# Tails of two-layer blocks: the first rows' sums turned by VectorE and placed by Pool, the others through row halves of TensorE

## The diff under test

`doubles` lists seven blocks: 1, 3, 4, 6 and 7 of pass 0 and the two put-off blocks of pass 1 (places 2 and 5 of that pass). These are the blocks with two layers but for block 0. Their tails had two 64-row matmuls for each of four tiles, one of them a product with the identity that turned the layer 0 sums. Now ScalarE saves the sums of layer 1 (or 2) in two copies, even tiles to the low partitions and odd tiles to the high ones, and TensorE weighs them with four matmuls, as it did already for most blocks of pass 1. The sums of layer 0 go by another way: ScalarE copies their 64 rows to SBUF, VectorE transposes them (in squares of 32x32), and Pool puts the squares in place with eight copies; VectorE reads the row terms' input from there and not from PSUM. PSUM's bank is free when both are saved (`wait_bank`).

```diff
@@ -47,7 +48,7 @@
           (1, 2, 0, UC), (1, 3, 0, UC))
 
 
-WEIGHTS = (("w1i", P, D), ("iw2", P, D), ("i2", P, D), ("w1s", P, D), ("w2s", P, D), ("we1", P, EV), ("we2", P, EV), ("b2", P, D), ("b_in", P, D),
+WEIGHTS = (("i2", P, D), ("w1s", P, D), ("w2s", P, D), ("we1", P, EV), ("we2", P, EV), ("b2", P, D), ("b_in", P, D),
            ("dN", P, 32), ("whid", P, HID), ("gbias", P, GATES), ("wg", D, 2 * D), ("a2", D, 2), ("wn", D, G3))
 
 
@@ -153,11 +154,14 @@
         half_d = sb("half_d", [P, IT])
         tally4 = sb("tally4", [P, 4, BLK], BF16)
         tally = sb("tally", [P, NB, BLK], BF16)
+
+        first_sums, first_squares = saved[:, 1, :], saved[:, 3, :]
+        first_rows = saved[:, 2, IT // 2 * P:].rearrange("p (t d) -> p t d", d=D)
         ones_bf = sb("ones_bf", [P, 1], BF16)
         ident = sb("ident", [P, P])
         ones = sb("ones", [P, 1])
         W = sb("W", [P, wwidth])
-        w1i_sb, iw2_sb, i2_sb, w1s_sb, w2s_sb, we1_sb, we2_sb, b2_sb, b_in_sb, dN, whid_sb, gbias_sb, wg_sb, a2_sb, wn_sb = (
+        i2_sb, w1s_sb, w2s_sb, we1_sb, we2_sb, b2_sb, b_in_sb, dN, whid_sb, gbias_sb, wg_sb, a2_sb, wn_sb = (
             W[0:parts, lo:hi] for parts, lo, hi in wcols.values())
         v2_sb = sb("v2_sb", [P, G3])
         eps_sb = sb("eps_sb", [P, 1])
...
@@ -269,6 +277,13 @@
 
         added = [i for i in range(NB - 1) if blocks[1][i] not in PUT_OFF]
 
+
+        doubles = [(0, i) for i in range(1, NB) if i not in PUT_OFF] + [(1, i) for i in range(NB) if blocks[1][i] in PUT_OFF]
+
+        def halves_of(p):
+
+            return (LOW, HIGH) if p == 0 else (HIGH, LOW)
+
         def tail_by_parity():
 
             return PS[:, 0:2, 0:IT // 2 * D].rearrange("p h (k d) -> p k h d", d=D)
@@ -339,6 +354,23 @@
                 pool.wait_ge(out_ready, hi)
                 pool.dma_start(out[:, lo:hi, :], X[:, lo:hi, :]).then_inc(stored, 16)
 
+            def place_first(p, i):
+
+                n = doubles.index((p, i))
+                pool.wait_ge(first_turned, n + 1)
+                if n > 0:
+                    pool.wait_ge(first_taken, n)
+                lo = halves_of(p)[1].start
+                for c in range(D // S):
+                    for q in range(P // S):
+                        src = first_squares[lo + c * S:lo + (c + 1) * S, :].rearrange("p (t q d) -> p t q d", q=P // S, d=S)
+                        pool.drain()
+                        ins = nc.gpsimd.tensor_copy(first_rows[q * S:(q + 1) * S, :, c * S:(c + 1) * S], src[:, :, q, :])
+                ins.then_inc(first_placed, 1)
+
+            for p, i in doubles:
+                place_first(p, i)
+            pool.drain()
             clear_diag(0)
             for b in range(NB):
                 if b + 1 < NB:
@@ -358,17 +390,23 @@
                 else:
                     pe.wait_ge(acc_saved, p * NB + i + 1)
 
+            def wait_bank(p, i):
+
+                wait_sums_out(p, i)
+                if (p, i) in doubles:
+                    pe.wait_ge(first_saved, doubles.index((p, i)) + 1)
+
             def tail12(p, i):
 
 
                 b = blocks[p][i]
                 wait_sums_out(p, i)
                 pe.wait_ge(tail_taken, p * NB + i)
-                if p == 1 and i in added:
+                if p == 1 and i in added or (p, i) in doubles:
                     for it in range(IT):
                         half = (LOW, HIGH)[it % 2]
-                        ins = pe.matmul(tail_by_parity()[:, it // 2, it % 2, :], folded_sums(0)[half, it // 2, :], w2s_sb[half, :],
-                                        start=True, stop=True)
+                        ins = pe.matmul(tail_by_parity()[:, it // 2, it % 2, :], folded_sums(0)[half, it // 2, :],
+                                        (w1s_sb, w2s_sb)[p][half, :], start=True, stop=True)
                     ins.then_inc(tail_ready, 1)
                     return
                 for it in range(IT):
@@ -376,12 +414,8 @@
                     if p == 0 and b == 0:
                         pe.matmul(first_tail(p)[:, it, :], saved[:, 0, cols], i2_sb, start=True, stop=True)
                         ins = pe.matmul(second_tail(p)[:, it, :], saved[:, 1, cols], w1s_sb, start=True, stop=True)
-                    elif (b in PUT_OFF) == (p == 0):
+                    else:
                         ins = pe.matmul(second_tail(p)[:, it, :], saved[:, 0, cols], (w1s_sb, w2s_sb)[p], start=True, stop=True)
-                    else:
-                        for half, into in ((LOW, (second_tail, first_tail)[p](p)), (HIGH, (first_tail, second_tail)[p](p))):
-                            ins = pe.matmul(into[:, it, :], saved[half, 0, cols], (w1i_sb, iw2_sb)[p][half, :],
-                                            start=True, stop=True)
                 ins.then_inc(tail_ready, 1)
 
             def sum_counts():
@@ -450,7 +484,7 @@
                     _, b, u, _ = uses[n]
                     wait_unit(pe, n)
                     if b >= 3 and u == 0:
-                        pe.wait_ge(acc_saved, b - 1)
+                        wait_bank(0, b - 2)
                     if b in PUT_OFF:
                         ins = sweep(4 + b % 2, H1, n, u == 0, u == UN - 1)
                     else:
@@ -468,7 +502,7 @@
                     i, j = divmod(k, UN)
                     wait_unit(pe, n)
                     if j == 0:
-                        wait_sums_out(*((1, i - 2) if i >= 2 else (0, NB + i - 2)))
+                        wait_bank(*((1, i - 2) if i >= 2 else (0, NB + i - 2)))
                     if b in PUT_OFF:
                         wide_sweep(4 + i % 2, 2, n, j == 0, j == UN - 1).then_inc(used, 1)
                     else:
@@ -711,6 +745,14 @@
                     nc.scalar.copy(saved[:, 0:2, :], PS[:, 6:8, :]).then_inc(acc_saved, 1)
                 elif p == 1 and i in added:
                     cross(0, 4 + i % 2, acc_saved)
+                elif (p, i) in doubles:
+                    n = doubles.index((p, i))
+                    new, first = halves_of(p)
+                    nc.scalar.copy(folded_sums(0)[LOW], by_tile_parity(4 + i % 2)[new, 0])
+                    nc.scalar.copy(folded_sums(0)[HIGH], by_tile_parity(4 + i % 2)[new, 1]).then_inc(acc_saved, 1)
+                    if n > 0:
+                        act.wait_ge(first_turned, n)
+                    nc.scalar.copy(first_sums[first, :], PS[first, 4 + i % 2, :]).then_inc(first_saved, 1)
                 else:
                     nc.scalar.copy(saved[:, 0, :], PS[:, 4 + i % 2, :]).then_inc(acc_saved, 1)
 
@@ -936,10 +978,22 @@
             def norms_before(p, i):
                 return len(NORMS) + p * NB + i
 
-            def row_terms(p, t):
-
-                dve.drain()
-                dve.tensor_tensor(wrow, first_tail(p), H0[:, t, :], ALU.mult).then_inc(tail_taken, 1)
+            def turn_first(p, i):
+                n = doubles.index((p, i))
+                first = halves_of(p)[1]
+                dve.wait_ge(first_saved, n + 1)
+                if n > 0:
+                    dve.wait_ge(first_placed, n)
+                dve.transpose(first_squares[first, :], first_sums[first, :]).then_inc(first_turned, 1)
+
+            def row_terms(p, i, t):
+
+                dve.drain()
+                if (p, i) in doubles:
+                    dve.wait_ge(first_placed, doubles.index((p, i)) + 1)
+                    dve.tensor_tensor(wrow, first_rows, H0[:, t, :], ALU.mult).then_inc(first_taken, 1)
+                else:
+                    dve.tensor_tensor(wrow, first_tail(p), H0[:, t, :], ALU.mult).then_inc(tail_taken, 1)
                 dve.drain()
                 dve.tensor_reduce(row_term[:, 0, :], wrow, AX_X, ALU.add)
                 dve.drain()
@@ -949,29 +1003,36 @@
 
             def tail1(b):
                 t = slice(b * IT, (b + 1) * IT)
+                if (0, b) in doubles:
+                    turn_first(0, b)
                 dve.wait_ge(tail_ready, b + 1)
-                ins = dve.tensor_tensor(X[:, t, :], X[:, t, :], second_tail(0), ALU.add)
-                if b in PUT_OFF:
+                if (0, b) in doubles:
+                    rows = X[:, t, :].rearrange("p (k h) d -> p k h d", h=2)
+                    ins = dve.tensor_tensor(rows, rows, tail_by_parity(), ALU.add)
+                else:
+                    ins = dve.tensor_tensor(X[:, t, :], X[:, t, :], second_tail(0), ALU.add)
+                if b > 0:
                     ins.then_inc(tail_taken, 1)
                 dve.drain()
                 norm_a(X[:, t, :], IT)
                 norm_b(H2[:, t, :], IT, norms_before(0, b)).then_inc(rows_ready, 1)
                 dve.tensor_tensor(X[:, t, :], X[:, t, :], b2_sb.rearrange("p (o d) -> p o d", o=1).to_broadcast([P, IT, D]), ALU.add)
                 if b not in PUT_OFF:
-                    row_terms(0, t)
+                    row_terms(0, b, t)
 
             def tail2(i):
                 b = blocks[1][i]
                 t = slice(b * IT, (b + 1) * IT)
```

(17 more changed lines are left out.)

## The program it belongs to

```python
h = relu(layernorm(x))      # H0
x = x + 1.0 - 0.1 * h - 0.01 * sum(h * (adj @ h), axis=1)           # layer 0, its row terms
h = relu(layernorm(x))      # H1
x = x + (adj @ h) @ weight                                          # layer 1
h = relu(layernorm(x))      # H2
x = x + adj @ (h @ W) + b                                           # layer 2
h = relu(layernorm(x))      # H3
x = x + layer3(h, adj)      # graph attention and two GRU cells, by the signs of adj
```

## The kernel as it stood

| | us |
|---|---|
| three runs | 572.71, 574.40, 574.49 (median 574.40) |
| the profiled execution: time, span | 574.41, 572.4 |
| TensorE busy | 560.0 (98%) |
| VectorE busy | 398.7 (70%) |
| ScalarE busy | 223.5 (39%) |
| Pool busy | 17.6 (3%) |
| granted clock of TensorE | 0.995 |

### Its profile

One profiled execution on the slowest core, in us unless ns is written; L12 is line 12 of the kernel. 1 busy time (PEld: TensorE's weight loads), 2 busy tenths in 40 slices (PEclk: granted clock), 3 DMA queues, 4 the chain that ended last, 5 costly groups with the idle time before them and its releaser, 6 DMA issues.

```text
span 572.4 us, 6802 instructions
## 1 busy us (share of the span) xinstructions
PE 560.0 (98%) x2420; PEld 253.5 (44%) x2420; DVE 398.7 (70%) x797; ACT 223.5 (39%) x353; POOL 17.6 (3%) x47
## 2 busy tenths in 40 slices
PE   7999999999999999999999999999999999999994
PEld 2235434444344443344334433454545555454762
DVE  5699999983669563569884033657776878778776
ACT  5899899400083830439420000023132232313231
POOL 0000000000000000000000000001020101010101
PEclk9999999999999999999999999999999999999998
DMA  8999987989997006999999994097979789898200
GB/s 305 425 371 407 413 332 270 386 339 419 433 425 334 0 1 247 430 428 428 422 365 431 429 427 210 4 347 311 392 314 389 315 311 346 325 379 325 123 1 19
DMA packets 14117, 180.00 MB, mean 314 GB/s; under 512 B 1664, under 2 KB 1792, under 8 KB 3584
## 3 DMA queue, kind: packets, MB, share of 16 engines
q1 hardware_dynamic: 13680, 178.48, 76.8%
q0 software_dynamic: 400, 1.05, 0.5%
HBM read 178.48 MB, written 1.05 MB: 314 GB/s over the span
## 4 chain that ended last, share of the span: by engine, by line
PE 93%; DMA 4%; SPq 1%; DVE 1%; issue 0%; DVEq 0%; ACT 0%; POOL 0%
PE PS L419 34%; PE PS L540 17%; PE PS L482 15%; PE PS L553 10%; PE PS L411 5%; DMA ring<-in_at 4%; PE PS L591 2%; PE PS L435 2%; PE PS L513 2%; PE PS L383 1%; PE PS L520 1%; SPq L301 1%; PE PS L528 1%; PE PS L504 1%; PE PS L370 1%; PE PS L380 0%
## 5 line engine op out<-in xcount | busy, mean ns | idle before, releaser
L419 PE MATMUL PS<-ring,H_buf 128*128 128x512 f32 x448 | 195.3, 595 | 0.0
L924 DVE SCALAR_TENSOR_TENSOR tally<-ring,tally 128x2048 bf16<-128x2048 f32 x56 | 128.4, 2293 | 5.2 <-issue 0.9
L419 PEld LDWEIGHTS PS<-ring,H_buf 128*128 128x128 f32 x448 | 84.3, 190 | 105.5 <-issue 105.3
L705 ACT ACTIVATE pos<-ring 128x2048 fp32r<-128x2048 f32 x64 | 122.3, 1911 | 6.2 <-DMA ring<-in_at 1.3
L540 PE MATMUL PS<-ring,H_buf 128*64 128x512 f32 x448 | 99.4, 596 | 0.5 <-issue 0.5
L1029 DVE TENSOR_SCALAR pos<-ring 128x1024 fp32r<-128x1024 f32 x128 | 80.3, 690 | 6.0 <-issue 3.5
L482 PE MATMUL PS<-ring,H_buf 128*64 128x512 f32 x384 | 84.4, 595 | 0.0
L553 PE MATMUL PS<-pos,H3HL 128*128 128x512 f32 x256 | 63.4, 399 | 0.1
L540 PEld LDWEIGHTS PS<-ring,H_buf 128*64 128x64 f32 x448 | 30.9, 137 | 60.6 <-issue 60.6
L553 PEld LDWEIGHTS PS<-pos,H3HL 128*128 128x128 f32 x256 | 46.8, 188 | 17.4 <-issue 7.4
L482 PEld LDWEIGHTS PS<-ring,H_buf 128*64 128x64 f32 x384 | 26.8, 137 | 52.3 <-issue 52.0
(11 more groups left out here) (142 smaller groups left out, 391.9 us busy)
## 6 DMA issues: line engine op xcount, KB each, us to landing
ring<-in_at SPq DMA_DIRECT2D x82, 2048.0 KB, 11.7
ring<-in_at SPq DMA_DIRECT2D x8, 512.0 KB, 9.1
W<-in_weights SPq DMA_DIRECT2D x1, 1012.0 KB, 20.4
out<-X POOLq DMA_DIRECT2D x7, 128.0 KB, 5.4
X<-in_x SPq DMA_DIRECT2D x2, 256.0 KB, 3.4
X<-in_x SPq DMA_DIRECT2D x1, 512.0 KB, 11.4
T<-in_biases SPq DMA_DIRECT2D x1, 225.0 KB, 22.2
out<-X POOLq DMA_DIRECT2D x2, 64.0 KB, 1.9
```

Source lines behind the costliest of these rows:

```text
L419: ins = pe.matmul(PS[:, bank, :], H_buf[:, u * UC + q, (0, D)[k - 1]:(2 * D, 3 * D)[k - 1]], ring[:, slot, q, :], start=first and q == 0, ...
L705: nc.scalar.activation(pos[:, 0:4, :], ring[:, uses[n][3], h * 4:h * 4 + 4, :], ACT.Sign, accum_out=sgn_col[:, at_ + h:at_ + h + 1]).then_ ...
L924: ins = dve.scalar_tensor_tensor(tally4[:], A, 0.0, tally4[:], ALU.is_gt, ALU.add)
```

## On the chip

The edit hardly moved the run time (-0.30%).

With the change the kernel takes 572.05 us (median of ten runs, 571.10 to 574.46); the kernel before, run beside it, takes 574.11 us (ten runs, 572.71 to 574.83). The ratio is 0.9970, with a 95% interval of 0.9956 to 0.9983: 1.0 to 2.5 us less. The forecast was 3.1 us less, 571.3 us.

A forecast was written before the change was run, and what follows sets the result against it. The prediction took TensorE to bound the kernel through passes 0 and 1. Seven tails at 0.45 us less each give 3.15 us, with added work on other engines hidden: 574.4 - 3.1 = 571.3 us, range 569.8 to 573.4.

The forecast's parts named there:

- TensorE is the bound and that what leaves its stream comes off the end: Passes 0 and 1: TensorE, busy 560.0 of 572.4 us, bounds the kernel; what leaves its stream between sweeps shortens the time.
- each of the seven tails saves 0.45 us: TensorE's stream in seven tails: four small matmuls, 0.59 us, replace eight, 1.04 us; 3.15 us less in all.
- the copies of the changed tails come in time for them: ScalarE's copies come during the next block's first sweep, 3.65 or 7.13 us; tightest is block 7, with 1.87 us.
- the rest of VectorE's tail covers Pool: Before the row terms VectorE may wait some us for Pool's eight copies; most of its 4.1 us tail covers that.
- VectorE's added work costs only if loads come late: VectorE's turn and wait for Pool cost only if its tallies free slots so late that loads delay a sweep.
- the ring: The slots for loaded units: it holds six units, given as cover for VectorE standing some us for Pool.
- The rival that late loads would make TensorE wait 0.8 us at each of the seven: Delayed VectorE tallies make loads late at the seven tails: 5.6 us more, 576.9 us; chance of slower 0.06.

## Review

### Why the gain was there and smaller than forecast

The main cause of the measured gain: TensorE sets the end of this kernel, and seven tails take 0.59 us of its stream in place of 1.04 us, 3.12 us in all. The main cause of what is missing: TensorE now waits 0.96 us, once, for the sums of another block, because ScalarE saves them too late: those of place 3 of pass 1, a block with one layer, next behind a changed tail. With one unit of ScalarE's signs moved behind that save, and nothing else, the wait is gone and the kernel takes 570.4 us in place of 572.05, against 574.0 before; the same move in the kernel before changes nothing (573.9 us). Of these 1.7 us the profiles show 0.97 us, the wait; the rest isn't explained. The measured gain of the change is 1.0 to 2.5 us, with 2.06 us between the medians, and 3.12 - 1.0 = 2.1 us lies inside.

- That TensorE is the bound and that what leaves its stream comes off the end: right. Its busy time fell by 3.8 us (0.7 us of that lies in the first 14 matmuls, 6.16 against 5.43 us, ahead of any tail), and with the late save out of the way the time fell by 2.6 to 4.0 us.
- That each of the seven tails saves 0.45 us, read from a tail of the same form elsewhere in the kernel: right to 0.01 us in each of the seven. The Trainium skill, "TensorE: Matmul & The Clock Gate", Part 3, says that the weights of one row group load while matmuls of another are in flight. The trace agrees: four matmuls that alternate between the row halves take 0.59 us, four over all 128 rows take 0.84 us in the profile before (91.57 to 92.41).
- That the copies of the changed tails come in time for them: right. The tightest, block 7's, were done at 212.63 us, 1.0 us ahead of the tail at 213.65.
- That the rest of VectorE's tail covers Pool: right. The eight copies took 3.2 to 3.8 us and no engine waited for Pool. It was close in blocks 1 and 3 of pass 0, where they ended 0.34 us ahead of the row terms (86.91 against 87.25 us in block 1).
- That VectorE's added work costs only if loads come late: this step failed. It looked at the changed tails and at the ring. The turn stands ahead of VectorE's norm, the norm ahead of ScalarE's square root, that ahead of four signs of 2.08 us, those ahead of the save of the next block, and the save ahead of the next tail. The kernel before had 0.6 us to spare on that path of 15 us, which a look at the next tail's fold would have shown (290.04 against 290.70 us). From the end of its tallies to the add VectorE takes 0.71 us with the turn, in place of 0.09; TensorE itself comes 0.45 us sooner; and the loads that start the path land 0.53 us later relative to it. 0.62 + 0.45 + 0.53 - 0.60 = 1.0 us. Without turn, copy and placing the wait was 0.41 us and the time 570.5 us; with the turn doubled the wait was 2.32 us, still at that one place, and the time 573.6 us.
- The rival that late loads would make TensorE wait 0.8 us at each of the seven: it did not come. TensorE waited for no load behind block 0.

What stays open in part is why the loads at the start of pass 1 take longer with the changed tails: of the eight issued there the quickest lands 8.5 to 8.7 us after its issue in five profiles (the one with the change in pass 0 alone among them), and 7.7 us in both profiles with the old tails. It is the same without Pool's and VectorE's added work, so it isn't that work. The DMA records show one thing that goes with it. A packet of instructions (16 KB, on a queue of its own) keeps one of the 16 DMA engines busy for 0.96 to 0.98 us. In the five profiles with changed tails it starts 5.0 to 5.6 us after the first of these loads is issued, in both profiles with the old tails 3.0 us ahead of that issue. Time and size fit the 0.8 to 1.0 us, but no run moved this packet alone, so that it is the cause isn't shown.

### What to carry to other kernels

When the bounding engine gets faster in steps, read for each block how long its inputs had been ready when it took them; the smallest of these margins, here 0.6 us, is spent first, and it may belong to a block that the change doesn't touch. Work that an engine does ahead of a save in program order (here signs) is a cheap thing to move: one unit of it behind the save gave the microsecond back, though the next input then came only 0.05 us ahead of the tail. The Trainium skill, "Perfetto Trace Analysis", Optimization Strategies, says that where the matmul engine waits for others, those that block the critical path are to be improved; the run with the moved signs shows it: the wait of 0.96 us is gone, with no work taken away.

### What the runs showed that was not expected

VectorE's transpose of 64x512 f32 takes 0.70 us. It turns squares of 32x32 only, so the squares had to be placed by other copies; the Trainium skill, "VectorE: DVE Perf Modes", The three transpose paths, says so too. Eight copies of 32 partitions by 128 elements on Pool take 0.33 us each on average and 3.2 to 3.84 us together with their drains, and neither shows anywhere in the time where the path has room.

The chance of a single profile is as large as the effects here: the end of block 0's sweeps varies by 1.1 us (38.27 to 39.39) and the wait at the border to pass 2 by 1.2 us (0 to 1.22) between profiles that don't differ there. So landmarks are read against the nearest common one. From the end of block 0's sweeps to the end of the span, less the wait at the border and the one at place 3, the four profiles with all seven tails changed have 529.7 to 529.8 us, with one turn, with two turns or with no work for layer 0, and the two with the old tails 532.7 and 532.8: 3.1 us between them, the seven tails. The one with five tails changed has 530.8, where five times 0.45 us would give 530.5; that 0.3 us is not explained.
